# Heads of the normalised rows made in the first stage, and 176 edge columns counted instead of 160

### What does this kernel compute?

```python
# 53125 edges, sorted by destination: 25000 random pairs in both directions and 3125 loops
def _L0_gnn_ref(x, edge_row, edge_col, weight, bias):
    support = x @ weight
    gathered = jnp.take(support, edge_col, axis=0)
    out = jax.ops.segment_sum(gathered, edge_row, num_segments=N_NODES)
    return out + bias

x = x + _L0_gnn_ref(_layernorm(x, axis=-1), src, dst, L0_gnn_weight, L0_gnn_bias)
x = x + _L0_ffn_ref(_layernorm(x, axis=-1)[None], ...)[0]
x = x + _L1_gnn_ref(_layernorm(x, axis=-1), L1_gnn_weight, edge_weight1, src, dst, edge_type_20)
x = x + _L1_ffn_ref(_layernorm(x, axis=-1)[None], ...)[0]
return x
```

### Which lines change?

In `front`, ScalarE writes `xn_h` from the normalised rows, five tiles at a time, while VectorE normalises; in `first_sum`, ScalarE's loop of seven head copies is gone, and VectorE's rests wait for the loaded piece alone. The seven rests are spread: pieces 0, 1 and 2 between the preparations, 3 and 4 in half 0, 5 and 6 in half 1. 44 groups (176 columns) are counted and 60 (240 columns) gathered, so there are 30 halves instead of 32; a unit has 11 columns of 11 nodes, and there are still 16 units. The one-hot of keys is 276 wide instead of 300. The counts of half 0 stand inside `sum_block`, ahead of its signal that the gathered groups have been used.

```diff
--- before.py
+++ after.py
@@ -56,7 +56,7 @@
 CLASSES, EARLY = 8, 4
 BATCH = 4
 NB = NBLK // BATCH
-DENSE, PART, NODES = 40, 10, 12
+DENSE, PART, NODES = 44, 11, 11
 RUN = 64
 WORDS, PLACE_BITS, LOW = 3, 6, 20
 COMPARES = [(block, block >> d) for block in (2, 4, 8, 16, 32, 64) for d in range(1, block.bit_length())]
@@ -302,7 +302,7 @@
                 nc.gpsimd.memset(valid[:, 0:NT - 1], 1.0)
                 nc.gpsimd.memset(late["zeros"][:, :], 0.0).then_inc(s_z, 1)
                 nc.gpsimd.iota(row_i[:, :], pattern=[[1, ST]], base=0, channel_multiplier=ST).then_inc(s_z, 1)
-                nc.gpsimd.iota(late["wide_i"][:, :], pattern=[[1, NT * NODES]], base=0, channel_multiplier=0)
+                nc.gpsimd.iota(late["wide_i"][:, :], pattern=[[1, NT * NODES + NT * NODES % 2]], base=0, channel_multiplier=0)
                 nc.gpsimd.iota(late["off_i"][:, :], pattern=[[-NODES, PART]], base=0, channel_multiplier=1)
                 nc.gpsimd.iota(place[:, :].rearrange("p (b e) -> p b e", e=RUN), pattern=[[0, GE // RUN], [1, RUN]],
                                base=0, channel_multiplier=0)
@@ -444,6 +444,11 @@
                 for to, m in ((ef[0:NG, SRC, :], 0), (node[0:NG, :], 2)):
                     nc.scalar.copy(to, raw[0:NG, m, :]).then_inc(s_cast, 1)
                 for n, (to, groups) in enumerate(((src_i, NG), (late["node_T"], DENSE), (dst_rel, NG))):
+                    if n == 2:
+                        for c in range(IT):
+                            act.wait_ge(s_xn, (c + 1) * U)
+                            part = slice(c * U, (c + 1) * U)
+                            nc.scalar.copy(late["xn_h"][:, part, :], normal[:, part, :]).then_inc(s_ev, 1)
                     act.wait_ge(s_t, n + 1)
                     nc.scalar.copy(to[:, :, :], bank[n][:, 0:CH * groups].rearrange("p (j g) -> p j g", j=CH))\
                         .then_inc(s_ev, 1)
@@ -478,16 +483,16 @@
 
         HALVES, COLUMNS = (NG - DENSE) // 2, DENSE * CH
         UNITS_D, KEYS, VIRTUAL = COLUMNS // PART, NT * NODES, PART * NODES
+        EVEN = KEYS + KEYS % 2
         SETS, DHOTS = 3, 10
         FURTHER_SET, BCH = SETS - 1, 2 * CH
         onehot = own("onehot", [P, SETS, 2, CH, P])
         turned = own("turned", [P, 3, KD, P])
-        hot_row, hot_key = own("hot_row", [P, DHOTS, P], F32R), own("hot_key", [P, DHOTS, KEYS], F32R)
+        hot_row, hot_key = own("hot_row", [P, DHOTS, P], F32R), own("hot_key", [P, DHOTS, EVEN], F32R)
         counts = own("counts", [P, 2, NT, PART, NODES], F32R)
         spare = xn[:, :, :].rearrange("p u d -> p (u d)")
         sums_s, own_sum, hot_sum, own_counts = spare[:, 0:D], spare[:, D:2 * D], spare[:, 2 * D:2 * D + P], spare[:, 2 * D + P:3 * D]
-        xn_h = own("xn_h", [P, NT, D], F32R)
-        xn_l = own("xn_l", [P, NT, D], F32R)
+        xn_h, xn_l = late["xn_h"], own("xn_l", [P, NT, D], F32R)
 
         TILES = 4
         back = [shared[:, RING * CH * D:].rearrange("p (t d) -> p t d", d=D), xn[:, 0:TILES, :]]
@@ -501,7 +506,7 @@
         srcrel_flat, dst_flat, ew_flat = (of[:, :, :].rearrange("p a b -> p (a b)") for of in (srcrel_i, dst_s, ew_s))
         part_i, key_f, row_f, tile_f = (of[:, at:at + COLUMNS].rearrange("p (j g) -> p j g", j=CH) for of, at in (
             (srcrel_flat, NG + 3 * UNITS_D), (dst_flat, 2 * PART), (ew_flat, 0), (ew_flat, COLUMNS)))
-        node_f, wide = late["node_T"], own("wide", [P, KEYS])
+        node_f, wide = late["node_T"], own("wide", [P, EVEN])
         dst_v, from_d, before_d = own("dst_v", [P, UNITS_D]), own("from_d", [P, UNITS_D]), own("before_d", [P, UNITS_D])
         v_f, v_i = own("v_f", [P, 4, UNITS_D]), own("v_i", [P, UNITS_D], I32)
         v_all = own("v_all", [P, UNITS_D, PART])
@@ -511,9 +516,10 @@
         first_use = onehot[0:1, FURTHER_SET].rearrange("p z j n -> p (z j n)")
         ends = first_use[:, 0:3 * COLUMNS].rearrange("p (i n) -> p i n", i=3)
         unit = first_use[:, 3 * COLUMNS:3 * COLUMNS + 10 * UNITS_D].rearrange("p (i n) -> p i n", i=10)
-        unit_i = first_use[:, 640:640 + 3 * UNITS_D].rearrange("p (i n) -> p i n", i=3).bitcast(I32)
-        wide_row = first_use[:, 688:688 + COLUMNS + 3 * UNITS_D]
-        before_f = first_use[:, 896:896 + NG]
+        used = 3 * COLUMNS + 10 * UNITS_D
+        unit_i = first_use[:, used:used + 3 * UNITS_D].rearrange("p (i n) -> p i n", i=3).bitcast(I32)
+        wide_row = first_use[:, used + 3 * UNITS_D:used + 6 * UNITS_D + COLUMNS]
+        before_f = turned[0:1, 2, 0, 0:NG]
         spans_d = srcrel_flat[0:1, 0:3 * UNITS_D].rearrange("p (i n) -> p i n", i=3)
         before_i = srcrel_flat[0:1, 3 * UNITS_D:3 * UNITS_D + NG]
         own_dst, own_tile = dst_flat[:, 0:PART], dst_flat[:, PART:2 * PART]
@@ -525,7 +531,7 @@
         s_key, s_tokens, s_bias = passing_sem("sum1_key_step"), passing_sem("sum1_tokens_written"), passing_sem("sum1_bias_added")
         s_prep, s_lim, s_ends = passing_sem("sum1_column_step"), passing_sem("sum1_column_limits"), passing_sem("sum1_limits_turned")
         s_row, s_wide = passing_sem("sum1_limits_row"), passing_sem("sum1_limits_everywhere")
-        s_head, s_rest = passing_sem("sum1_row_heads"), passing_sem("sum1_row_rests")
+        s_rest = passing_sem("sum1_row_rests")
         s_dhot, s_count, s_kept = passing_sem("sum1_column_onehots"), passing_sem("sum1_column_counted"), passing_sem("sum1_counts_copied")
         s_parts, s_sums, s_mhot = passing_sem("sum1_partial_sums"), passing_sem("sum1_partial_sums_copied"), passing_sem("sum1_partial_onehot")
         s_ohot, s_ocount, s_okept = passing_sem("sum1_own_onehots"), passing_sem("sum1_own_counted"), passing_sem("sum1_own_counts_copied")
@@ -606,9 +612,6 @@
                         act.wait_ge(s_sumT, unit_of_dense(d - 1) + 1)
                     nc.scalar.copy(sums_s[0:VIRTUAL, :], bank[4][0:VIRTUAL, 0:D]).then_inc(s_sums, 1)
 
-                for c, tiles in enumerate(BACKS):
-                    act.wait_ge(s_back[c % 2], 16 * (c // 2 + 1))
-                    nc.scalar.copy(xn_h[:, tiles[0]:tiles[-1] + 1, :], back[c % 2][:, 0:len(tiles), :]).then_inc(s_head, 1)
                 for k in range(HALVES):
                     if k > 0:
                         for m in counted(k):
@@ -865,10 +868,11 @@
                     link(nc.vector.scalar_tensor_tensor(out=dst_v[:, :], in0=v_f[:, SHIFT, :], scalar=-float(P),
                                                         in1=v_f[:, BASE, :], op0=ALU.mult, op1=ALU.add))
 
-                def row_rests():
-                    for c, tiles in enumerate(BACKS):
+                def row_rests(*parts):
+                    for c in parts:
+                        tiles = BACKS[c]
                         part = slice(tiles[0], tiles[-1] + 1)
-                        dve.wait_ge(s_head, c + 1)
+                        dve.wait_ge(s_back[c % 2], 16 * (c // 2 + 1))
                         nc.vector.tensor_tensor(xn_l[:, part, :], back[c % 2][:, 0:len(tiles), :],
                                                 xn_h[:, part, :].bitcast(F32), ALU.subtract).then_inc(s_rest, 1)
                         if c == len(BACKS) - 3:
@@ -927,15 +931,19 @@
                 limits()
                 first_onehot(0)
                 sources()
+                row_rests(0)
                 unit_limits()
+                row_rests(1)
                 first_onehot(1)
                 places()
                 for m in counted(0):
                     column_onehots(m)
-                row_rests()
+                row_rests(2)
                 for k in range(HALVES):
                     for m in counted(k + 1):
                         column_onehots(m)
+                    if k < 2:
+                        row_rests(3 + 2 * k, 4 + 2 * k)
                     if 0 < k < HALVES - 1:
                         first_onehot(k + 1)
                     further_windows(k)
@@ -957,7 +965,7 @@
                     pe.wait_ge(s_dhot, m + 1)
                     if m >= 2:
                         pe.wait_ge(s_kept, m - 1)
-                    nc.tensor.matmul(bank[6 + m % 2][:, 0:KEYS], hot_row[:, m % DHOTS, :], hot_key[:, m % DHOTS, :],
+                    nc.tensor.matmul(bank[6 + m % 2][:, 0:EVEN], hot_row[:, m % DHOTS, :], hot_key[:, m % DHOTS, :],
                                      start=True, stop=True).then_inc(s_count, 1)
 
                 def sum_rows(slot, k, to, between):
@@ -1046,14 +1054,17 @@
                         pe.nop()
                     pe.nop()
 
-                def sum_block(k, between):
+                def sum_block(k):
                     u, g = unit_of(k), DENSE + 2 * k
                     further = pe.value_load(spans[0:1, 2, g:g + 1], min_val=0, max_val=NT - 1)
 
                     pe.wait_ge(s_hot, k + 1)
                     if u >= 2:
                         pe.wait_ge(s_turn, u - 1)
-                    sum_rows(k % 2, k, sumT(u % 2), between).then_inc(s_sumT, 1)
```

(13 more changed lines are left out.)

### What did one profiled run look like?

One profiled execution on the slowest core, in us unless ns is written; L12 is line 12 of the kernel. 1 busy time (PEld: TensorE's weight loads), 2 busy tenths in 40 slices (PEclk: granted clock), 3 DMA queues, 4 the chain that ended last, 5 costly groups with the idle time before them and its releaser, 6 DMA issues. The chain is left out here.

```text
span 1786.4 us, 25153 instructions
## 1 busy us (share of the span) xinstructions
PE 1392.6 (78%) x7392; PEld 1187.5 (66%) x7393; DVE 878.3 (49%) x2689; ACT 392.8 (22%) x808; POOL 741.6 (42%) x774
## 2 busy tenths in 40 slices
PE   1398899895699959998988856877875991399992
PEld 0298888891588848887766645666664781388882
DVE  6655665546678875322222225555657765211212
ACT  0132222223223213222111110000003771111220
POOL 0567777764000000046577757777761003211110
PEclk9799999998799979999999978999997996699997
DMA  6434433330100015579999986888760001311004
GB/s 179 154 103 151 126 97 105 105 94 1 47 1 0 0 42 195 200 275 345 328 371 362 363 316 194 261 264 262 222 196 24 1 0 39 97 44 42 29 24 155
DMA packets 147331, 259.70 MB, mean 145 GB/s; under 512 B 22299, under 2 KB 83633, under 8 KB 147052
## 3 DMA queue, kind: packets, MB, share of 16 engines
q0 software_dynamic: 35184, 95.54, 17.4%
q1 hardware_dynamic: 62274, 86.39, 14.2%
q10 hardware_dynamic: 49722, 75.98, 11.9%
HBM read 148.55 MB, written 109.28 MB: 144 GB/s over the span
## 5 line engine op out<-in xcount | busy, mean ns | idle before, releaser
L1723 POOL DMA_INDIRECT p_early_rows<-rel_d,srcrel_i x208 | 198.6, 955 | 414.4 <-ACTq L1782 335.8
L634 POOL DMA_INDIRECT hT<-xn_d,src_i x256 | 257.2, 1005 | 133.0 <-issue 71.9
L1214 PE MATMUL bank<-hT,sum_onehot 128*128 128x256 f32 x832 | 209.4, 410 | 77.2 <-DMA hT<-rel_d,srcrel_i 40.8
L1214 PEld LDWEIGHTS bank<-hT,sum_onehot 128*128 128x128 f32 x832 | 165.9, 205 | 120.7 <-DMA hT<-rel_d,srcrel_i 48.8
L1151 POOL DMA_INDIRECT hT<-rel_d,srcrel_i x208 | 203.7, 980 | 74.7 <-issue 59.4
L246 PE MATMUL bank<-p_w_h,xTh 128*128 128x512 f32 x500 | 203.2, 406 | 36.8 <-DVE hT L1861 16.8
L1861 DVE COPY hT<-bank 128x512 f32<-128x512 f32 x125 | 86.4, 691 | 273.3 <-DMA rel_d<-hT 187.3
L247 PE MATMUL bank<-p_w_l,xTh 128*128 128x512 f32 x500 | 198.9, 398 | 0.0
L248 PE MATMUL bank<-p_w_h,xTl 128*128 128x512 f32 x500 | 198.5, 397 | 0.0
L972 PE MATMUL bank<-sum_onehot,hT 128*128 128x128 f32 x1024 | 153.2, 288 | 27.2 <-DMA hT<-xn_d,src_i 27.2
L972 PEld LDWEIGHTS bank<-sum_onehot,hT 128*128 128x128 f32 x1024 | 143.9, 202 | 34.9 <-DMA hT<-xn_d,src_i 32.7
(11 more groups left out here) (411 smaller groups left out, 2501.3 us busy)
## 6 DMA issues: line engine op xcount, KB each, us to landing
rel_d<-hT ACTq DMA_DIRECT2D x240, 256.0 KB, 5.0
early_d<-p_early_rows SPq DMA_DIRECT2D x52, 512.0 KB, 6.0
hT<-early_d SPq DMA_DIRECT2D x52, 512.0 KB, 4.3
wd_s<-in_L_ffn_Wd SPq DMA_DIRECT2D x8, 1024.0 KB, 8.1
p_w_raw<-in_L_gnn_weight ACTq DMA_DIRECT2D x20, 256.0 KB, 4.1
sorted_d<-zeros SPq DMA_DIRECT2D x8, 514.0 KB
se_rows<-sorted_d SPq DMA_DIRECT2D x8, 514.0 KB, 3.8
hT<-xn_d,src_i POOLq DMA_INDIRECT x256, 2.8
```

The source lines that it names most:

```text
L634: nc.gpsimd.indirect_dma_start(out=ring[:, n % RING, j, :], out_offset=None, in_=xn_d, in_offset=bass.IndirectOffsetOnAxis(ap=src_i[:, j, ...
L1214: last = nc.tensor.matmul(bank[b][:, 0:D], onehot[:, slot, k, :], row, start=(k == 0), stop=(k == CLASSES - 1))
L1723: nc.gpsimd.indirect_dma_start(out=rows[:, i, n, :].bitcast(I32), out_offset=None, in_=rel_rows, in_offset=bass.IndirectOffsetOnAxis(ap=sr ...
```

### What were the times without the change?

| | |
|---|---|
| time, median of 3 runs | 1782.49 us (1781.44 to 1789.65) |
| the profiled execution: time / span | 1788.17 us / 1786.4 us |
| PE busy | 1392.6 us (78%) |
| DVE busy | 878.3 us (49%) |
| POOL busy | 741.6 us (42%) |
| ACT busy | 392.8 us (22%) |
| mean granted TensorE clock | 0.915 of full speed |
| HBM | 144 GB/s over the span |

### What did the forecast say?

GpSimd's gathers were taken to bound the first sum. Removing most of the hole (-16 us) and sixteen gathers (-20), with 3 us of new stall given back, made -33 us, hence 1749 us, range 1739 to 1763.

### Did it help?

Change in run time: -1.5%.

| | before | after |
|---|---|---|
| time, median of 4 runs | 1784.51 us (1781.44 to 1789.65) | 1758.38 us (1756.57 to 1759.27) |
| ratio | | 0.9846 (95% interval 0.9828 to 0.9865) |
| span of the profiled execution | 1786.4 us | 1757.2 us |
| last gather of `first_sum` issued | 394.00 us | 363.41 us |
| first statistics of the next stage | 406.03 us | 374.97 us |

What follows compares the result with a forecast made beforehand.

Steps and rivals of the forecast that it cites:

- The gathers set the pace, TensorE has about 1 us to spare in a half of 10 us.: First sum, 44 to 400 us: gathers cost 1.25 us each without pause; TensorE is busy 34 to 36 of 40 us.
- The added counting on TensorE: First sum, each half: more counting for TensorE, about 0.3 us by estimate, staying under 10 us.
- The hole comes from ScalarE, which makes all heads before it copies a count; 16 us.: First sum, until 94.15 us: GpSimd stands 16.18 us as the ring fills; earlier heads remove most of 16.2 us.
- Given back: 3 us of new stall, from VectorE's rests among the one-hots.: First sum, halves 0 to 2: rests among the one-hots wait for loads, costing GpSimd 3 us of new stall.
- Sixteen gathers at 1.25 us are 20 us.: First sum, GpSimd: sixteen gathers fewer, at 1.25 us each, save 20 us.
- The later stages only start earlier.: After the first sum: later stages only start earlier, with no further term in the sum of -33 us.
- The feared recount: First sum: a column spanning over 11 nodes has its unit recounted, 160 us, about 1909 us in all; chance 3 in 100.

### Why the forecast held, and which of its terms were off

The forecast was 1749 us (1739 to 1763), and 1758.4 us were measured, in the slow half of the range. The main cause of the measured outcome: GpSimd's indirect transfers set the pace of the first sum, and the change both removes sixteen of them and takes out most of a hole of 16.18 us in their row. From the first gather's start to the last one's the row is 349.8 us long before and 319.3 us after, 30.5 us less, and the time fell by 26 us between the medians.

1. **"The gathers set the pace, TensorE has about 1 us to spare in a half of 10 us."** Shown. With one gather of eight left out and TensorE's work untouched, the first sum ended 24.45 us earlier, 0.87 us for each of 28 halves, and TensorE was then busy for 39.4 to 40 of 40 us. With the new sizes alone, and the hole still there, the kernel took 1768.68 us, beside 1787.76 us for the kernel before, and the first sum ended 19.8 us earlier. The added counting on TensorE, put at 0.3 us a half, came to 0.36 us in the window from 280 to 320 us (36.32 to 37.74 us busy, at a granted clock of 1.00 in both).

2. **"The hole comes from ScalarE, which makes all heads before it copies a count; 16 us."** The hole and its price were right: with the heads moved, the rests spread and the old sizes, the kernel took 1771.22 us, beside the same 1787.76, and the longest stall was 2.4 us. The reason was only part of it. With the heads in the first stage but VectorE's seven rests still in a row, a stall of 11.29 us came back and the kernel took 1766.76 us: VectorE then waits for the loads of the rows and builds no one-hots until 82.68 us. The profile of before names ScalarE because the third count, which waited 22.01 us, needs ScalarE's first count copy alone (the forecast called it the second); VectorE's next one-hots began 0.2 us behind that copy.

3. **"Given back: 3 us of new stall, from VectorE's rests among the one-hots."** The size was right (2.94 us), but by luck, for the cause was another. The 17th gather waited for the signal that its ring slots are free, and the change had put that signal behind the counts of half 0. With the signal ahead of the counts again it went without a stall. The two rests ahead of the one-hots matter through this alone: they start the counts 2.4 us later (64.11 instead of 61.68 us). In the changed kernel no rest waited for its load. A wait of TensorE behind the late rests, as the forecast had in mind, did occur, 3.50 us at half 2, and cost GpSimd nothing.

4. **"Sixteen gathers at 1.25 us are 20 us."** This is the mis-sized term. The row's account is 12.4 us less in gathers (257.2 to 244.8), 4.9 us less between them, and 13.2 us less in the long stall, 30.5 in all; so sixteen gathers fewer brought 17.3 us net. The price of a gather was right: with the new sizes alone the first sum ended 19.8 us earlier. What the sum put at nothing is that the other 240 change too: the mean of one rose from 1005 to 1020 ns, 3.6 us in all. In the changed kernel the gather at 69.91 us took 3.53 us and the one at 78.90 us 2.31 us, and both ended 0.8 us after a rest. These two alone are 3.9 us above the usual 0.95 us; before, two gathers that met rests were 2.7 us above it. That is 1.2 of the 3.6 us; what is left is spread over many gathers, and its cause is not shown.

5. **"The later stages only start earlier."** Held within what can be seen: 1380.4 us before and 1382.2 us after, where the profiled executions spread over 1377 to 1384 us. The forecast of 33 us thus lost 2 us in the first sum. Of the 5 us between 31 and the 26 of the medians, 1.9 are this remainder, and 3 are that the profiled execution of the kernel before stood 3.7 us above its median and that of the changed kernel 0.6 us; neither can be told from the spread. Another 2 us of the distance between 1749 and 1758.4 us lie in the base, which the fourth run of the kernel before moved from 1782.49 to 1784.51 us.

6. **The feared recount** of a column with more than 11 nodes did not occur: neither trace has the recount's instructions, and the first sum shows no time for one.

The two parts (the heads and rests with the old sizes, and the new sizes alone) brought 15.3 and 19.8 us at the end of the first sum, 35.1 together, where the whole change brought 31.1. Of the 4 us between, the sums of the gathers' lengths show 3.7: they fell by 1.4 us with the heads and rests moved and the old sizes, and the whole change kept 244.8 us where the new sizes alone had 242.5. Which gather meets which VectorE instruction differs from one execution to the next, and one profile of each can't say how much of this is chance.

### What carries over to other kernels?

Find the engine whose row of instructions has no gaps in the steady part, count what one instruction costs there with its issue, and price a change by the instructions and the holes that it takes from this row; here 33 us were forecast, and the first sum ended 31 us earlier. A wait that names one engine may have a second engine right behind it with the same delay, so look at what every engine of the stage does during the hole before moving one of them. When work moves ahead of a "buffer free" signal, the producer pays for it even if the consumer doesn't; here it paid 2.94 us.

### What did the runs show of the hardware?

A gather that begins while one of VectorE's long instructions runs is held until that instruction is over. In the changed kernel the gather at 78.90 us began while a rest ran (a rest is the loaded rows less their heads, an instruction on two operands); that rest and the next one ended, at 80.39 us, and the gather ended 0.82 us later, at 81.21 us. The usual length of a gather is 0.95 us. The gather at 69.91 us ended 0.82 us after its second rest. The adding of the bias, a two-operand instruction of 1.47 us on VectorE, does the same. A gather that begins just before such an instruction is as a rule not held, as the first pair of lines shows (all are lines of the changed kernel's timeline):

```profile
57.79 0.95 POOL L637 DMA_INDIRECT hT<-xn_d,src_i  x1 [0.30 <-issue]
57.84 1.23 DVE L876 TENSOR_TENSOR sum_xn_l<-xn,xn_h 128x1024 fp32r<-128x1024 f32 x1
...
225.24 1.47 DVE L920 TENSOR_TENSOR x_all<-x_all,bias_s 128x1280 f32<-128x1280 f32 x1
225.51 2.02 POOL L637 DMA_INDIRECT hT<-xn_d,src_i  x1 [0.30 <-issue]
```

The first sums of all eight traces agree. 60 gathers began during a two-operand instruction of 1.2 to 1.5 us and more than 0.15 us before its end, and every one ended 0.80 to 0.84 us after that instruction or, six of them, after the next one right behind it. Of 37 that began up to 0.6 us before such an instruction and not during another, 34 took 0.94 to 1.06 us; the other three, the one at 69.91 us among them, took 2.40 to 3.53 us, and what sets them apart is open.

With the rests made by an instruction on one operand (the loaded rows times a constant) it took 0.69 us, and the gather beside it 1.86 us, so this form holds it too, for its own shorter time.

The Trainium skill's page "SBUF — State Buffer", section "Who interferes with whom", says that VectorE and GpSimd share a pair of ports to the buffer, that copies and `tensor_scalar` in a two-port mode can lock GpSimd out and so starve its transfers of descriptors, and that a VectorE instruction with two inputs in the buffer contends with a GpSimd instruction that reads from it; it infers that `tensor_tensor` does not stop the writing of descriptors. For the one-operand rest the trace agrees (1.86 and 1.59 us). For `tensor_tensor` it does not agree with the inference: all three long gathers above stand beside one, and the measurement decides. The rule on two inputs may be what holds these gathers, as they take their row numbers from `src_i` in the buffer; no run here tests it.
